# First attention layer: attention outputs with v stationary, probabilities normalised ahead of their transposes

## What was changed

The inverse row sums are computed in four parts and applied by GpSimd to the probabilities, before TensorE transposes them. The outputs have v (128 tokens x 64) stationary and the 128 columns of the transposed probabilities moving; even heads write partitions 0 to 63 of the bank and odd heads 64 to 127, so o is already transposed and is only copied. The transposes of o are gone. The scale of the scores is multiplied into `a_wk` once, and the maxima are negated as they are taken, so that each half of a group can start its exponentials by itself. The order of banks and of each engine's steps is changed to match.

```diff
+        wk_scaled = sem("wk_scaled")
...
-        A_ORDER = [(4, "O1", -1), (0, "xT", 1), (5, "OT0", -1), (2, "tT", 0), (3, "cT", 1), (0, "qk0", 1),
-                   (7, "OT1", -1), (4, "S10", 0), (2, "S11", 0), (5, "Y", -1), (6, "v0", 0), (7, "P00", 0),
-                   (1, "P01", 0), (5, "C", -4), (0, "qk2", 1), (7, "tnr", -1), (3, "qk3", 1), (1, "qk1", 1), (5, "x2T", -2),
+        A_ORDER = [(4, "O1", -1), (0, "xT", 1), (2, "tT", 0), (3, "cT", 1), (0, "qk0", 1),
+                   (4, "S10", 0), (2, "S11", 0), (5, "Y", -1), (6, "v0", 0), (5, "C", -4), (0, "qk2", 1), (7, "P00", 0),
+                   (1, "P01", 0), (3, "qk3", 1), (7, "tnr", -1), (1, "qk1", 1), (5, "x2T", -2),
...
+            def a_normalise_probs(s, g, par):
+                pool.wait_ge(a_inv_ready[g], s.times(2, par + 1))
+                heads = probs[:, g, par * 4:par * 4 + 4, 0:T]
+                nc.gpsimd.tensor_tensor(heads, heads, inv_sum[:, g, par * 4:par * 4 + 4].unsqueeze(2).broadcast_to([128, 4, T]),
+                                        ALU.mult).then_inc(a_probs_ready[g], 1)
...
             def a_half(h):                          # GpSimd
                 a_biases(h(0))
+                a_normalise_probs(h(0), 0, 0)
                 a_rsqrt(h(-2), BACK)
+                a_normalise_probs(h(0), 0, 1)
                 a_rsqrt(h(-1), FRONT)
+                a_keep(h(-2))
+                a_normalise_probs(h(0), 1, 0)
                 a_rsqrt(h(-1), MIDDLE)
+                a_normalise_probs(h(0), 1, 1)
                 ctx_norm(h(0))
                 x1_norm_of_v(h(-1))
-                a_keep(h(-2))
                 a_spread_rows(h(-4))
...
             def a_exps(s, g, par):                  # ScalarE
-                act.wait_ge(neg_top_ready[g], s.times(1, 1))
+                act.wait_ge(neg_top_ready[g], s.times(2, par + 1))
...
             def a_maxima(s, g, par):                # VectorE
-                nc.vector.tensor_reduce(top[:, g, par * 4:par * 4 + 4], b[:, :].rearrange("p (j k) -> p j k", j=4),
-                                        AX.X, ALU.max).then_inc(top_ready[g], 1)
-
-            def a_neg_top(s, g):
-                dve.wait_ge(top_ready[g], s.times(2, 2))
-                nc.vector.tensor_scalar(neg_top[:, g, :], top[:, g, :], -HD ** -0.5, None, ALU.mult).then_inc(neg_top_ready[g], 1)
+                nc.vector.tensor_reduce(neg_top[:, g, par * 4:par * 4 + 4], b[:, :].rearrange("p (j k) -> p j k", j=4),
+                                        AX.X, ALU.max, negate=True).then_inc(neg_top_ready[g], 1)
...
-            def a_outputs(s, g):                    # VectorE
-                for par in range(2):
-                    taken(dve, AQ, f"S{g}{par}", s)
-                links_inv[g](dve, s, nc.vector.reciprocal(inv_sum[:, g, :], row_sum[:, g, :]))
-                b = read(dve, AQ, f"O{g}", s)
-                done = nc.vector.tensor_tensor(o[...], b[...], inv_sum[...], ALU.mult)
-                drained(AQ, f"O{g}", done)
+            def a_inverse(s, g, par):
+                taken(dve, AQ, f"S{g}{par}", s)
+                nc.vector.reciprocal(inv_sum[:, g, par * 4:par * 4 + 4], row_sum[:, g, par * 4:par * 4 + 4]).then_inc(a_inv_ready[g], 1)

             def a_o_copy(s):                        # VectorE; ScalarE's likewise, from O0
-                copy(AQ, "OT1", s, oT[:, 0, 4:8, :], lambda b: b[:, :].rearrange("p (c t) -> p c t", c=4))
+                copy(AQ, "O1", s, oT[:, 0, 4:8, :], lambda b: b[:, :].rearrange("p (c t) -> p c t", c=4))
...
             def a_p_turn(s, g, par):                # TensorE
-                b = fill(pe, AQ, f"P{g}{par}", s, [f"S{g}{par}"])
+                pe.wait_ge(a_probs_ready[g], s.times(2, par + 1))
+                b = fill(pe, AQ, f"P{g}{par}", s)
...
             def a_outputs(s, g):                    # TensorE
                 b = fill(pe, AQ, f"O{g}", s, [f"P{g}0", f"P{g}1", f"v{g}"])
-                for h in range(UNIT):
-                    done = nc.tensor.matmul(b[:, h * HD:(h + 1) * HD], pT[:, g, h % 2, (h // 2) * T:(h // 2 + 1) * T],
-                                            v[:, s.parity, (UNIT * g + h) * HD:(UNIT * g + h + 1) * HD], start=True, stop=True)
+                for j in range(4):
+                    for par in range(2):
+                        h = UNIT * g + 2 * j + par
+                        done = nc.tensor.matmul(b[64 * par:64 * par + 64, j * T:(j + 1) * T], v[:, s.parity, h * HD:(h + 1) * HD],
+                                                pT[:, g, par, j * T:(j + 1) * T], start=True, stop=True)
                 filled(AQ, f"O{g}", done)
-
-            def a_o_turn(s, g):
-                b = fill(pe, AQ, f"OT{g}", s, [f"O{g}"])
-                for c in range(4):
-                    done = turn(b[:, c * T:(c + 1) * T], o[:, 0, (4 * g + c) * 128:(4 * g + c + 1) * 128], 128)
-                filled(AQ, f"OT{g}", done)
...
             def a_half(h):                          # TensorE
                 a_outputs(h(-1), 1)
                 a_x_turn(h(1))
-                a_o_turn(h(-1), 0)
                 ctx_side(h(0))
                 a_ctx_turn(h(1))
                 a_qk(h(1), 0)
-                a_o_turn(h(-1), 1)
                 a_scores(h(0), 1)
                 a_project(h(-1))
                 a_v(h(0), 0)
                 places(h(-4), AQ, a_chosen, SOFTMAX + CHOOSING)
+                a_qk(h(1), 2)
                 a_p_turn(h(0), 0, 0)
                 a_p_turn(h(0), 0, 1)
-                a_qk(h(1), 2)
+                a_qk(h(1), 3)
                 ctx_norm_row(h(-1))
-                a_qk(h(1), 3)
                 a_qk(h(1), 1)
                 x2_turn(h(-2))
                 a_outputs(h(0), 0)
                 x1_turn(h(-1))
...
```

More of the change, by code:

```diff
@@ L359, in build @@
         t_norm_l_ready = sem("t_norm_l_ready")
-        top_ready, neg_top_ready = [sem(f"top_ready{g}") for g in range(2)], [sem(f"neg_top_ready{g}") for g in range(2)]
+        wk_scaled = sem("wk_scaled")
+        neg_top_ready = [sem(f"neg_top_ready{g}") for g in range(2)]
+        a_inv_ready, a_probs_ready = [sem(f"a_inv_ready{g}") for g in range(2)], [sem(f"a_probs_ready{g}") for g in range(2)]
         a_links_stats = [Links(sem(f"dve_a_stats{n}"), 1) for n in range(3)]
-        links_inv = [Links(sem(f"dve_inv{g}"), 1) for g in range(2)]
         links_y, links_cos = Links(sem("dve_y"), 3), Links(sem("dve_cos"), 3)
@@ L664, in _ @@
             a_rsqrt, a_biases, ctx_norm = staged(a_rsqrt), staged(a_biases), staged(ctx_norm)
-            x1_norm_of_v, a_keep = staged(x1_norm_of_v), staged(a_keep)
+            x1_norm_of_v, a_keep, a_normalise_probs = staged(x1_norm_of_v), staged(a_keep), staged(a_normalise_probs)
             def a_half(h):
                 a_biases(h(0))
+                a_normalise_probs(h(0), 0, 0)
                 a_rsqrt(h(-2), BACK)
+                a_normalise_probs(h(0), 0, 1)
                 a_rsqrt(h(-1), FRONT)
+                a_keep(h(-2))
+                a_normalise_probs(h(0), 1, 0)
                 a_rsqrt(h(-1), MIDDLE)
+                a_normalise_probs(h(0), 1, 1)
                 ctx_norm(h(0))
                 x1_norm_of_v(h(-1))
-                a_keep(h(-2))
                 a_spread_rows(h(-4))
@@ L846, in a_exps @@
                     k = par * (UNIT // 2) + j
-                    done = nc.scalar.activation(probs[:, g, k, 0:T], b[:, j * T:(j + 1) * T], ACT.Exp, scale=HD ** -0.5,
+                    done = nc.scalar.activation(probs[:, g, k, 0:T], b[:, j * T:(j + 1) * T], ACT.Exp,
                                                 bias=neg_top[:, g, k:k + 1], accum_out=row_sum[:, g, k:k + 1])
@@ L864, in a_o_copy @@
             def a_o_copy(s):
-                copy(AQ, "OT0", s, oT[:, 0, 0:4, :], lambda b: b[:, :].rearrange("p (c t) -> p c t", c=4))
+                copy(AQ, "O0", s, oT[:, 0, 0:4, :], lambda b: b[:, :].rearrange("p (c t) -> p c t", c=4))
             def a_v_copy(s):
@@ L906, in a_half @@
                 ctx_side(h(0))
-                a_o_copy(h(-1))
                 route_exp(h(-3))
+                a_exps(h(0), 0, 0)
                 a_ctx_turned(h(1))
+                a_exps(h(0), 0, 1)
                 a_qk_copy(h(1), 0)
-                a_exps(h(0), 0, 0)
-                a_exps(h(0), 0, 1)
                 a_v_copy(h(0))
+                a_exps(h(0), 1, 0)
                 a_p_copy(h(0), 0)
-                a_exps(h(0), 1, 0)
-                ctx_norm_row(h(-1))
                 a_exps(h(0), 1, 1)
                 a_qk_copy(h(1), 3)
+                ctx_norm_row(h(-1))
+                a_qk_copy(h(1), 1)
                 x2_turned(h(-2))
+                a_o_copy(h(0))
                 x1_turned(h(-1))
-                a_qk_copy(h(1), 1)
                 x1_side(h(-1))
@@ L1095, in a_maxima @@
                 b = read(dve, AQ, f"S{g}{par}", s)
-                nc.vector.tensor_reduce(top[:, g, par * 4:par * 4 + 4], b[:, :].rearrange("p (j k) -> p j k", j=4),
```

(66 more changed lines are left out.)

## The computation

```python
def _L0_attn_ref(x, w_q, w_k, w_v, w_proj, b_proj, ln_gamma, ln_beta):
    q = split_heads(x @ w_q); k = split_heads(x @ w_k); v = split_heads(x @ w_v)   # [32, 16, 128, 64]
    attn = jnp.einsum('bnqd,bnkd->bnqk', q, k) * scale                             # scale = 64 ** -0.5
    attn = jax.nn.softmax(attn, axis=-1)
    o = jnp.einsum('bnqk,bnkd->bnqd', attn, v)
    o = o.transpose(0, 2, 1, 3).reshape(x.shape[0], x.shape[1], 1024)
    y = o @ w_proj + b_proj + x
    ...                                                                            # layer norm
```

## Where the time went without the edit

| | value |
|---|---|
| median of 3 runs (lowest to highest) | 2062.12 us (2060.05 to 2068.14) |
| the profiled execution: time, span | 2064.61 us, 2062.8 us |
| TensorE matmul busy, whole span | 1837.2 us (89%) |
| VectorE, ScalarE, GpSimd busy, whole span | 75%, 60%, 45% |
| busy in 300 to 400 us (first layer): TensorE matmul, VectorE, ScalarE, GpSimd | 99.04, 74.52, 64.02, 37.03 us |
| TensorE's granted clock in 300 to 400 us | 1.00 |

### Its profile

The page is one execution under the profiler, slowest core; times in us unless marked ns, Lnnn a source line. Parts: engine busy times, 40 slices in busy tenths (PEclk is TensorE's granted clock), DMA queues, the critical chain, the costliest instruction groups (busy, mean ns, idle before and its releaser), DMA issues.

```text
span 2062.8 us, 48788 instructions
## 1 busy us (share of the span) xinstructions
PE 1837.2 (89%) x14101; PEld 1522.8 (74%) x14102; DVE 1552.1 (75%) x4995; ACT 1233.3 (60%) x4663; POOL 934.0 (45%) x1664
## 2 busy tenths in 40 slices
PE   3999999999998468999999999999999999689980
PEld 2888888888887346788888888888888888556660
DVE  1677777777777326998898898898898898456667
ACT  2666666666564125787787787787787787222220
POOL 1133333333333234465565565565565453246661
PEclk9999999999998678999999999999999999589995
DMA  6200000000000114000000000000000000011114
GB/s 203 49 9 15 15 10 15 14 10 14 15 10 9 46 29 133 10 14 12 14 12 11 14 13 11 14 14 10 14 15 9 14 8 4 21 40 50 49 46 122
DMA packets 76615, 58.56 MB, mean 28 GB/s; under 512 B 20928, under 2 KB 68192, under 8 KB 76256
## 3 DMA queue, kind: packets, MB, share of 16 engines
q1 hardware_dynamic: 55280, 33.11, 5.8%
q0 software_dynamic: 8448, 17.35, 3.6%
q10 hardware_dynamic: 12784, 6.94, 1.1%
HBM read 35.83 MB, written 19.44 MB: 27 GB/s over the span
## 4 chain that ended last, share of the span: by engine, by line
PE 50%; DVE 6%; issue 3%; ACT 1%; DMA 1%; POOL 0%; DVEq 0%; ACTq 0%; POOLq 0%; SPq 0%
PE bank L1809 13%; PE bank L2034 9%; PE bank L2124 6%; PE bank L2077 5%; PE bank L2233 3%; PE bank L2109 3%; PE bank L2245 3%; PE bank L2091 3%; PE bank L2055 2%; PE bank L1933 1%; PE bank L2135 1%; PE bank L2027 1%; PE bank L2092 1%; DVE a_wp L1414 1%; DVE a_wk L1414 1%
## 5 line engine op out<-in xcount | busy, mean ns | idle before, releaser
L952 ACT ACTIVATE probs<-probs,neg_top 128x130 f32<-128x130 f32 (+1 forms) x1024 | 397.4, 400 | 4.5 <-DVE neg_top L1465 4.2
L1809 PE MATMUL bank<-ident,probs 128*128 128x128 f32 x1624 | 237.8, 280 | 36.7 <-issue 18.6
L1809 PEld LDWEIGHTS bank<-ident,probs 128*128 128x128 f32 x1624 | 193.7, 147 | 76.3 <-issue 65.5
L952 ACT ACTIVATION_READ_ACCUMULATOR probs<-probs,neg_top 128x1 f32 x1024 | 203.3, 199 | 0.0
L847 ACT ACTIVATE probs<-bank,neg_top 128x128 f32<-128x128 f32 x512 | 181.7, 386 | 35.5 <-DVE neg_top L1101 35.5
L1079 DVE COPY pT<-bank 128x512 f32<-128x512 f32 (+2 forms) x272 | 155.1, 571 | 58.7 <-PE bank L1809 57.2
L706 POOL TENSOR_TENSOR r_norm<-norm,minus_half 128x32 f32<-128x32 f32 x32 | 173.9, 5435 | 30.0 <-DVE norm L1408 30.0
L684 POOL TENSOR_TENSOR d_var_eps<-d_mean_var,eps 128x1 f32<-128x1 f32 x128 | 24.2, 189 | 330.4 <-DVE d_mean_var L1366 330.4
L835 ACT ACTIVATE pT<-bank 128x512 f32<-128x512 f32 x192 | 114.5, 596 | 89.5 <-PE bank L1809 88.1
L1809 PE MATMUL bank<-ident,o 128*128 128x128 f32 x832 | 138.4, 285 | 19.5 <-issue 15.2
L1809 PEld LDWEIGHTS bank<-ident,o 128*128 128x128 f32 x832 | 100.2, 144 | 74.1 <-issue 49.6
(11 more groups left out here) (340 smaller groups left out, 5216.4 us busy)
## 6 DMA issues: line engine op xcount, KB each, us to landing
f_w<-in_L_ffn_W SPq DMA_DIRECT2D x32, 256.0 KB, 5.3
probs<-lists SPq DMA_DIRECT2D x72, 64.5 KB, 1.8
f_w<-results_of ACTq DMA_DIRECT2D x16, 256.0 KB, 3.8
ctx_in<-in_ctx SPq DMA_DIRECT2D x64, 48.0 KB, 1.7
xin<-in_x SPq DMA_DIRECT2D x32, 64.0 KB, 1.8
rows_in<-t_b SPq DMA_DIRECT2D x1, 2048.0 KB, 13.0
xin<-X SPq DMA_DIRECT2D x32, 64.0 KB, 1.9
t_b<-in_L_ffn_b SPq DMA_DIRECT2D x1, 2048.0 KB, 10.5
```

The source lines that it names most:

```text
L952: done = nc.scalar.activation(probs[:, unit % 2, k, first:], sims[:, unit % 2, k, first:], ACT.Exp, scale=scale, bias=neg_top[:, unit, k:k ...
L1809: return nc.tensor.transpose(out, src, ident[0:k, 0:k])
```

## Timing with the edit

Slower: a run takes 6.5% more time than it did.

The changed kernel took 2198.28 us, the median of 4 runs (2195.18 to 2199.93), against 2064.12 us for the kernel before on the same occasions: a ratio of 1.065, 95% interval 1.062 to 1.068, 134 us slower.

The account below looks back on a forecast made before the run. TensorE bounds the first layer: per sequence 1.0 us (transposes) plus 1.5 (outputs) less 0.2 (tiling changes) and 0.3 (waits) nets 2.0; by 32 sequences, 64 us off 2062 gives 1998 us, between 1978 and 2032 in 8 cases of 10.

Parts of the forecast that it names:

- TensorE is the limit and gets less work: First layer: TensorE 99% busy; per sequence, dropped transposes of o save about 1.0 us, outputs in two column tiles 1.5 us.
- GpSimd has room for four products: First layer: four GpSimd multiplications, 1058 ns each, add 4.2 us per sequence on an engine busy 37%, which fits.
- I charge 0.3 us for waits: Per first-layer sequence: shorter outputs leave less cover for the chain from projection through two normalisations to x1's transpose; 0.3 us.
- The rival for a slower kernel: First layer: serial tiles and exposed reciprocal-GpSimd-transpose chain cost 1.5 us against 1.0 saved; 2078 us; slower by over 0.5%: 0.05.

## Looking back

### Why the prediction was wrong

The main cause of the 134 us is a PSUM bank that VectorE handed to TensorE 2.8 us late in nearly every sequence, and TensorE's clock, which fell to half after that wait. The change moved VectorE's product of the cosine, which empties bank 3, from the head of VectorE's list to a place behind two maxima, a copy of o and a reciprocal that waits for ScalarE's exponentials; TensorE needs bank 3 for the transpose of the next context, a step that reads nothing of the cosine. The wait for the exponentials is the smaller part, 0.56 us of VectorE's idle time.

With that transpose put into another bank, and nothing else edited, the changed kernel took 2095.25 us instead of 2198.28 us. With one other small result moved too, it took 2062.69 us, the time of the kernel before (ratio 0.9996). With the cosine moved late in the kernel before and nothing else changed, that one took 2166.13 us instead of 2063.97 us.

- **TensorE is the limit and gets less work.** It was the limit, and it does get less work. The outputs of one group of heads hold it for 1.03 us instead of 1.83 us, those of the other for 1.10 us instead of 1.73 us: 1.4 us saved in a sequence where 1.5 us was forecast, so the column tiles do overlap. The transposes of o are gone, 1.06 us for a sequence. Together 2.5 us, or 80 us for 32 sequences. But it did not stay the limit: it then idled 16% of the time between 300 and 400 us.
- **GpSimd has room for four products.** Right in size, 1.04 us each where 1.06 us was forecast, and TensorE never waited for the probabilities. But the forecast took the cost as GpSimd's alone. While a product runs, some of VectorE's operations stand still: the normalisation of x1, the output of the attention block, took 0.98 us instead of 0.35 us, and TensorE waits for x1. With the products cut to one column it took 0.35 us again, and the wait for x1 fell from 1.26 to 0.46 us. So the 0.3 us that the forecast charged for this chain is near what was left without GpSimd's products, and the other 0.8 us are theirs.
- **"I charge 0.3 us for waits."** This is the step that failed. The runs show 4.0 us of waits in a sequence, 2.76 us for bank 3 and 1.26 us for x1, and 2.7 us lost to the half clock behind the first. I followed only the new chain, from exponentials to the transposes of the probabilities, and the one from the projection to x1. The first was short enough. I did not ask what else had moved back in VectorE's list, nor which bank TensorE takes next from VectorE.
- **The clock was not in the sum at all.** The kernel before ran its first layer at a granted clock of 1.00 with almost no waits, so the forecast took full clock for granted. With 24 useless transposes put into the wait, so that TensorE stayed busy, the changed kernel took 2111.55 us in one run: the clock alone is 87 us.
- **The rival for a slower kernel**, tiles one after another and an exposed chain through GpSimd, named mechanisms of which neither happened.

The sum as it came: 80 us for bank 3 (29 waits in the whole loop), 41 us for x1 (31 waits), 87 us for the clock, less 80 us of work: 128 us, where 134 us were measured.

Why did the saving of 80 us not appear once the transpose of the context and the other small result had other banks? There two waits remained, 1.27 us for x1 and 0.82 us for another bank that VectorE empties, 2.1 us or 67 us for 32 sequences. TensorE's work became shorter, and VectorE's chain from the projection to x1 did not. The remaining 0.4 us for a sequence I put to small gaps, among them one of about 0.1 us ahead of the outputs and one behind the transpose that follows them; I did not test them apart. Putting the cosine back at the head of VectorE's list instead gave 2099.52 us: the wait of 2.8 us went, but a wait of 1.6 us came at the bank of the outputs and 0.7 us at that of the projection. What an arrangement with neither wait would take was not tried.

### What to carry to other kernels

When a step is put into an engine's ordered list, or moved forward in it, go through everything that now stands behind it, and for each entry that empties a buffer ask who fills that buffer next, even where the two have no data in common. Price a new wait of TensorE with the clock in mind: here 2.8 us of waiting cost another 2.7 us afterwards, while shorter waits often cost nothing more. And price work moved to GpSimd also by what VectorE does in the meantime.

### What the runs showed of the hardware

**The clock can fall after a wait of less than 3 us.** In the changed kernel the granted clock was 0.56 from 317.3 to 324.3 us, right after an idle stretch of 2.76 us, and 1.00 from 324.3 to 334.0 us; pairs of q and k matmuls started 0.43 us apart instead of 0.22 us, the lower of the two levels, 1.2 GHz instead of 2.4 GHz. The Trainium skill, "TensorE: Matmul & The Clock Gate", Part 1, says that the clock is throttled by default and activity releases it, and its table has two states, half and full rate; the two paces of the trace agree. It did not fall every time: with GpSimd's products cut down, the same wait of 2.8 us was followed once by full and once by half pace. Shorter waits did either too. Waits of 1.6 us and less, three to a sequence, left the clock at 1.00 in 300 to 400 us when the cosine was put first; with the transpose of the context alone in another bank, a wait of 1.61 us was followed by full pace at 305.48 us and by half pace at 325.38 us (clock 0.57 from 326.0 to 330.0 us). The runs do not settle what decides between the two.

**VectorE stands still beside GpSimd, in some operations only.** VectorE's timeline of the changed kernel, a copy from PSUM and the normalisation of x1:

```profile
303.74 0.69 DVE L1091 COPY pT<-bank 128x512 f32<-128x512 f32 x1
...
307.07 0.98 DVE L1102 TENSOR_SCALAR x<-y,d_mean_var,d_rstd 128x128 f32<-128x128 f32 x1 [0.75 <-POOL d_rstd L626]
```

and the GpSimd products beside them:

```profile
303.75 1.04 POOL L649 TENSOR_TENSOR probs<-probs,inv_sum 128x512 f32<-128x512 f32 x1 [0.84 <-DVE inv_sum L1117]
...
306.93 1.04 POOL L649 TENSOR_TENSOR probs<-probs,inv_sum 128x512 f32<-128x512 f32 x1
```

The copy starts with a product and takes its usual 0.69 us. The normalisation, from SBUF to SBUF, starts 0.14 us after a product and ends 0.08 us after it, at 308.05 us: it waited for all of it. The sum of the cosine and x, with two inputs in SBUF, did the same (1056 ns instead of 292 ns). The Trainium skill, "SBUF — State Buffer", section "Who interferes with whom", says that the two engines share a pair of ports which one instruction holds for its whole length, and that VectorE needs it for two SBUF inputs or in its two-port modes; the three operations of this trace agree.
